# Gated delta rule block: decay factors from broadcast cumulative rows on ScalarE, and both value heads in one VectorE operation

## What was changed

The running sums of g are computed once, before the pipeline, as rows (one per head and chunk), and stored in DRAM. For each item SyncE loads its 8 rows, broadcast to all 128 partitions, into gm (512 KB), and one GpSimd affine_select puts -1e30 where the token of the column comes before that of the partition. ScalarE computes dec as eight exponentials of 128x128, each with a bias per partition: minus the running sum plus the logarithm of beta. The two decay matmuls of an item and the eight GpSimd multiplications are gone. Since dec now holds beta, the scalar that multiplies the products no longer differs between the heads: VectorE makes lt, and pt straight from the PSUM bank, for both heads in one operation per chunk, and kqm is gone. The ScalarE copy us needs no scale, so one operation covers both heads. In VectorE's order all of pt now comes between the two halves of lt; the second half of pt was in the next slot before. The transposes of v for the second head wait for pt, where they waited for kqm.

```diff
+            def load_rows(a):                               # SyncE, once per item
+                need(sp, S["d_ready"], a.n * NU)
+                row = a.half * KH + a.k
+                sp.dma_start(gm[:, :, :].rearrange("p u i -> p (u i)"),
+                             g_scr[row:row + 1, :].to_broadcast([P, NU * C])).then_inc(S["rows_in"], 16)
...
-            def masked_g(a):                                # GpSimd
...
-                    for c in range(NC):
-                        pool.tensor_scalar(gm[:, unit(h, c), :], mask_incl[:, :], scalar_of(a, G_, c, h), 1.0,
-                                           ALU.mult, ALU.mult).then_inc(S["gm_ready"], 1)
+            def mask_rows(a):
+                pool.affine_select(out=gm[:, :, :], in_=gm[:, :, :], compare_op=ALU.is_ge, fill=LOG_MIN,
+                                   base=0, pattern=[[0, NU], [1, C]], channel_multiplier=-1
+                                   )._wait_ge(S["rows_in"], a.n * 16 + 16).then_inc(S["rows_masked"], 1)
...
             def decay(a, h):                                # ScalarE
-                act.activation(dec[:, h * NC:(h + 1) * NC, :], PB[h][:, :].rearrange("p (c i) -> p c i", c=NC), ACT.Exp
-                               )._wait_ge(S["d_done"], a.n * 2 + h + 1).then_inc(S["d_ready"], 1)
+                for c in range(NC):
+                    u = unit(h, c)
+                    act.activation(dec[:, u, :], gm[:, u, :], ACT.Exp, bias=scalar_of(a, LOG_COL, c, h)
+                                   )._wait_ge(S["rows_masked"], a.n + 1).then_inc(S["d_ready"], 1)
...
-                    for h in range(2):
-                        e = NAA + h * NC + j
-                        act.activation(us[:, h, :], X[:, (2 + h) * P:(3 + h) * P], ACT.Copy, scale=sca[c.r][:, e:e + 1]
-                                       ).then_inc(S["u_ready"], 1)
+                    act.activation(us[:, :, :], X[:, 2 * P:4 * P].rearrange("p (h i) -> p h i", h=2), ACT.Copy
+                                   ).then_inc(S["u_ready"], 1)
...
+                for c in range(lo, hi):                     # VectorE, systems(s, lo, hi)
+                    dve.scalar_tensor_tensor(out=both(lt[s.l], c), in0=kkm[:, c, :].unsqueeze(1).to_broadcast([P, 2, C]),
+                                             scalar=nrk2[:, c:c + 1], in1=both(dec, c), op0=ALU.mult, op1=ALU.mult
+                                             ).then_inc(S["lt_ready"], 1)
+            def products(s):
...
                 for c in range(NC):
-                    u, e = unit(h, c), NAA + h * NC + c
-                    dve.scalar_tensor_tensor(out=lt[s.l][:, u, :], in0=kkm[:, c, :], scalar=sca[s.r][:, e:e + 1],
-                                             in1=dec[:, u, :], op0=ALU.mult, op1=ALU.mult).then_inc(S["lt_ready"], 1)
...
+                    dve.scalar_tensor_tensor(out=both(pt[s.r], c),
+                                             in0=PB[1][:, c * C:(c + 1) * C].unsqueeze(1).to_broadcast([P, 2, C]),
+                                             scalar=nrk2[:, c:c + 1], in1=both(dec, c), op0=ALU.mult, op1=ALU.mult
+                                             )._wait_ge(S["kq_done"], s.f + 1).then_inc(S["pt_ready"], 1)
...
                 if s is not None:                           # VectorE's order in a slot
                     solve(s, 15, 16)
+                if a is not None:
+                    systems(a, 0, 2)
                 if full(a):
-                    mask_kq(a)
-                if a is not None:
-                    systems(a, 0)
+                    products(a)
                 if d is not None:
                     state(d, 1)
+                if a is not None:
+                    systems(a, 2, NC)
...
-            def decay(a, h):                                # TensorE, twice per item
-                pe.wait_ge(S["gm_ready"], a.n * NU + (h + 1) * NC)
-                mm(PB[h][:, :], mask_after[:, :], gm[:, h * NC:(h + 1) * NC, :].rearrange("p c i -> p (c i)"),
-                   start=True, stop=True)._wait_ge(S["conv_start"], a.part(2 + h)).then_inc(S["d_done"], 1)
...
             def k_rows(s):
-                pe.wait_ge(S["d_ready"], n * 2 + 2)
+                pe.wait_ge(S["conv_start"], s.part(3))
...
             def v_rows(s, h):
                 elif s.full:
-                    pe.wait_ge(S["kqm_ready"], s.f + 1)
+                    pe.wait_ge(S["pt_ready"], s.f * NC + NC)
```

More of the change, by code:

```diff
@@ L53 @@
 GATE_MIN = 0.25
-BETA, G_, EXP_G, EXP_REST, EXP_ALL = range(5)
-RQ, NK, EGQ, NAA, NAR = 0, NC, 2 * NC, 4 * NC, 6 * NC
+BETA, LOG_COL, EXP_G, EXP_REST, EXP_ALL = range(5)
+RQ, NK, EGQ, NAR = 0, NC, 2 * NC, 4 * NC
 RING = 4
 VEC = (0, 1, 3, 4)
+LOG_MIN = -1e30
 ITEMS = HALVES * KH
@@ L192, in adaln_block @@
         vs = [vs_all[:, r, :, :] for r in range(RING)]
-        sca = [sb(f"sca{r}", [P, 8 * NC]) for r in range(RING)]
+        sca = [sb(f"sca{r}", [P, 6 * NC]) for r in range(RING)]
         lt = [sb(f"lt{l}", [P, NU, C]) for l in range(3)]
@@ L207, in adaln_block @@
         kkm = sb("kkm", [P, NC, C])
-        kqm = sb("kqm", [P, NC, C])
+        g_rows = sb("g_rows", [P, HALVES, C])
         ss = sb("ss", [P, 2 * NC])
         sums = sb("sums", [P, 2 * NC])
-        rk2 = sb("rk2", [P, NC])
+        nss = sb("nss", [P, NC])
+        nrk2 = sb("nrk2", [P, NC])
         solve_tmp = sb("solve_tmp", [NU * NSB, SB * SB // 4 + SB])
@@ L246, in adaln_block @@
         gate_sign = flat(lt[2])[:, 0:2 * D].rearrange("p (g d) -> p g d", g=2)
[L247 to L250, removed]
+        ab = flat(lt[2])[:, 512:512 + 2 * NCC * VH].rearrange("p (s c h) -> p s c h", s=2, c=NCC)
+        ab_abs, ab_exp = (flat(dec)[:, i * 512:i * 512 + 2 * NCC * VH].rearrange("p (s c h) -> p s c h", s=2, c=NCC)
+                          for i in range(2))
+        ab_ln = flat(kkm)[:, 0:2 * NCC * VH].rearrange("p (s c h) -> p s c h", s=2, c=NCC)
         zeros = flat(us_end)
         l_scr = nc.dram_tensor("l_scratch", [NU * NBL, BL * BL], F32, kind="Internal").ap()
+        g_scr = nc.dram_tensor("g_scratch", [HALVES * KH, NU * C], F32, kind="Internal").ap()
         t_scr = nc.dram_tensor("t_scratch", [NU * NBL, BL * BL], F32, kind="Internal").ap()
@@ L323, in _ @@
             sp.wait_ge(S["scratch_zero"], 16)
+            for t in range(HALVES):
+                sp.wait_ge(S["rows_copied"], 1)
+                for c in range(NC):
+                    sp.dma_start(g_scr[t * KH:(t + 1) * KH, :].rearrange("k (h c i) -> c (k h) i", h=2, c=NC)[c],
+                                 g_rows[c * VH:(c + 1) * VH, t, :]).then_inc(S["rows_out"], 16)
+            sp.wait_ge(S["rows_out"], HALVES * NC * 16)
+            sp.wait_ge(S["ht_psum"], HALVES * KD)
+            def load_rows(a):
[3 more added lines that the diff above has]
+                             g_scr[row:row + 1, :].to_broadcast([P, NU * C])).then_inc(S["rows_in"], 16)
+            load_rows(Item(0))
             def diagonal(b):
@@ L372, in slot @@
                     load_wc(s)
+                if a is not None and a.n + 1 < ITEMS:
+                    load_rows(Item(a.n + 1))
                 if a is not None:
@@ L457, in key_norms @@
             def key_norms(s):
-                pool.tensor_tensor(sca[s.r][:, NK:NK + NC], ss[:, NC:2 * NC], plus_half[:, :], ALU.pow
-                                   )._wait_ge(S["ssk_eps"], s.n + 1).then_inc(S["nk_ready"], 1)
+                pool.wait_ge(S["ssk_ready"], s.n * NC + NC)
+                pool.tensor_scalar(ss[:, NC:2 * NC], sums[:, NC:2 * NC], 1.0, EPS_NORM, ALU.mult, ALU.add).then_inc(S["ssk_eps"], 1)
+                pool.wait_ge(S["ssk_eps"], s.n + 1)
+                pool.tensor_tensor(sca[s.r][:, NK:NK + NC], ss[:, NC:2 * NC], plus_half[:, :], ALU.pow).then_inc(S["nk_ready"], 1)
             def query_scalars(s):
@@ L528, in slot @@
                     step(c, 1)
-                if a is not None and a.n + 1 < ITEMS:
-                    masked_g(Item(a.n + 1))
                 if a is not None:
@@ L538, in slot @@
                     gates(d, 0)
-            masked_g(Item(0))
+                if a is not None and a.n + 1 < ITEMS:
+                    mask_rows(Item(a.n + 1))
+            mask_rows(Item(0))
             slots(slot)
@@ L578, in _ @@
             act.wait_ge(S["in_conv"], 16)
+            act.wait_ge(S["col_ready"], 1)
             def evacuate(a, i):
@@ L597, in decay @@
             def decay(a, h):
-                need(act, S["lt_ready"], a.n * NU)
-                need(act, S["pt_ready"], a.f * 2)
-                act.activation(dec[:, h * NC:(h + 1) * NC, :], PB[h][:, :].rearrange("p (c i) -> p c i", c=NC), ACT.Exp
-                               )._wait_ge(S["d_done"], a.n * 2 + h + 1).then_inc(S["d_ready"], 1)
+                need(act, S["lt_ready"], a.n * NC)
+                need(act, S["pt_ready"], a.f * NC)
+                for c in range(NC):
+                    u = unit(h, c)
```

(64 more changed lines are left out.)

46 lines of the change are left out of this document (20 added, 26 removed).

## What the kernel has to compute

```python
beta = sigmoid(b)
g = -exp(A_log) * softplus(a + dt_bias)
q = l2norm(q) / sqrt(128); k = l2norm(k)          # 16 key heads, each used by 2 value heads
def step(state, inp):                              # over 1024 tokens, 32 value heads, all float32
    state = state * exp(g_t)
    kv_pred = k_t @ state
    delta = b_t * (v_t - kv_pred)
    state = state + outer(k_t, delta)
    return state, q_t @ state
```

## Baseline

| What | Value |
|---|---|
| median of 3 runs | 1149.04 us (1148.45 to 1159.68) |
| profiled execution, its own time | 1145.36 us |
| its span, slowest core | 1143.6 us (cores: 1139.0 to 1143.6) |
| PE busy | 1021.6 us (89%) |
| VectorE (DVE) busy | 871.7 us (76%) |
| ScalarE (ACT) busy | 789.5 us (69%) |
| GpSimd (POOL) busy | 431.2 us (38%) |
| chain that ended last, by engine | PE 61%, ACT 17%, DVE 9%, issue 9%, DMA 2% |
| L1248, projection matmuls, of that chain | 16% |
| L1256, matmuls of the decay, of that chain | 3% |
| mean granted TensorE clock of this core | 0.956 of full speed |

### Its profile

One profiled execution on the slowest core, in us unless ns is written; L12 is line 12 of the kernel. 1 busy time (PEld: TensorE's weight loads), 2 busy tenths in 40 slices (PEclk: granted clock), 3 DMA queues, 4 the chain that ended last, 5 costly groups with the idle time before them and its releaser, 6 DMA issues.

```text
span 1143.6 us, 34143 instructions; the slowest of 8 cores (1139.0 to 1143.6 us)
## 1 busy us (share of the span) xinstructions
PE 1021.6 (89%) x11406; PEld 726.0 (63%) x11406; DVE 871.7 (76%) x2607; ACT 789.5 (69%) x2297; POOL 431.2 (38%) x826
## 2 busy tenths in 40 slices
PE   5677899999999999999999999999999999888587
PEld 5333566767666676666666767676766666676345
DVE  2578888888888888888889898988888888532222
ACT  1555778787878787878787877878787878443210
POOL 2332235353443435362625353535344342322200
PEclk9878999999999999999999999999999999788789
DMA  4012121212122121211111212121211211140000
GB/s 142 1 30 54 34 52 32 52 32 53 34 35 52 34 52 34 52 35 41 32 43 34 50 35 53 32 52 30 53 34 36 51 34 34 16 137 20 1 1 19
DMA packets 144828, 47.16 MB, mean 41 GB/s; under 512 B 137328, under 2 KB 137584, under 8 KB 144272
## 3 DMA queue, kind: packets, MB, share of 16 engines
q1 hardware_dynamic: 144512, 44.46, 18.0%
q10 hardware_dynamic: 144, 0.52, 0.1%
HBM read 38.01 MB, written 6.95 MB: 39 GB/s over the span
## 4 chain that ended last, share of the span: by engine, by line
PE 61%; ACT 17%; DVE 9%; issue 9%; DMA 2%; ACTq 1%; POOL 0%; DVEq 0%; SPq 0%; POOLq 0%
PE pb L1248 16%; PE x_ L1437 5%; ACT squares L617 4%; PE x_ L1425 4%; PE y L1329 3%; PE pb L1256 3%; PE j_ L1394 3%; PE j_ L1387 3%; PE x_ L1408 3%; PE v_ L1314 3%; ACT squares L631 2%; PE q_ L1414 2%; ACT us_end L700 2%; PE q_ L1443 2%; ACT squares L712 2%
## 5 line engine op out<-in xcount | busy, mean ns | idle before, releaser
L893 DVE SCALAR_TENSOR_TENSOR cv_th<-raw,conv_par,cv_th 128x512 f32<-128x512 f32 x336 | 253.5, 755 | 21.2 <-ACT cv_th L594 17.3
L1248 PE MATMUL pb<-ht,wa 128*128 128x512 f32 (+1 forms) x512 | 225.7, 565 | 4.0 <-ACT vs L641 4.0
L1248 PEld LDWEIGHTS pb<-ht,wa 128*128 128x128 f32 x512 | 90.6, 197 | 69.0 <-issue 67.5
L1017 DVE SCALAR_TENSOR_TENSOR states<-states,table,x_ 128x128 f32<-128x128 f32 x224 | 67.2, 340 | 76.3 <-PE x_ L1437 75.7
L449 POOL TENSOR_SCALAR gm<-mask_incl,table 128x128 f32<-128x128 f32 x256 | 109.5, 445 | 32.5 <-PE pb L1256 32.5
L966 DVE TENSOR_TENSOR solve_tmp<-blocks,tinv 64x15 f32<-64x15 f32 (+7 forms) x480 | 103.8, 216 | 10.6 <-DMA blocks<-l_scratch 1.7
L969 DVE TENSOR_TENSOR tinv<-tinv,solve_tmp 64x15 f32<-64x15 f32 (+7 forms) x480 | 105.8, 221 | 7.9
L499 POOL TENSOR_TENSOR gt<-ob,sg 128x256 f32<-128x256 f32 x64 | 48.9, 764 | 160.3 <-PE v_ L1324 158.4
L593 ACT ACTIVATE raw<-pb 128x512 f32<-128x512 f32 x112 | 66.6, 595 | 55.2 <-PE pb L1248 54.4
L700 ACT ACTIVATE us_end<-x_,sca 128x128 f32<-128x128 f32 x256 | 79.9, 364 | 33.6 <-PE x_ L1425 32.6
L1437 PE MATMUL x_<-us_end,ktok 128*128 128x256 f32 x256 | 88.4, 428 | 15.6 <-ACT us L706 14.8
(11 more groups left out here) (186 smaller groups left out, 2199.0 us busy)
## 6 DMA issues: line engine op xcount, KB each, us to landing
wa<-w_qkv SPq DMA_DIRECT2D x32, 512.0 KB, 4.5
wc<-w_c SPq DMA_DIRECT2D x16, 512.0 KB, 3.8
l_scratch<-lt SPq DMA_DIRECT2D x128, 32.0 KB, 1.7
t16t<-t_scratch SPq DMA_DIRECT2D x32, 128.0 KB, 2.5
blocks<-l_scratch SPq DMA_DIRECT2D x64, 32.0 KB, 2.2
t_scratch<-tinv SPq DMA_DIRECT2D x64, 32.0 KB, 1.9
cv_th<-w_gu SPq DMA_DIRECT2D x1, 2048.0 KB, 12.2
pt<-x SPq DMA_DIRECT2D x3, 512.0 KB, 10.3
```

What stands on the lines that cost most here:

```text
L893: dve.scalar_tensor_tensor(out=cv[:, i, :], in0=raw[:, i, TAIL - j:TAIL - j + TOK], scalar=conv_par[:, a.k, i, j:j + 1], in1=cv[:, i, :], ...
L1248: last = mm(PB[i % 2][:, 0:tokens.stop - tokens.start], wa[a.p][:, k, i * P:(i + 1) * P], ht[a.half][:, k, tokens], start=(k == 0), stop=( ...
```

## Forecast, written ahead of the run

The limit was taken to pass within each slot from PE to ScalarE, then VectorE in full slots. Gain 1.1 us, loss 1.9: 0.8 lost per pair, 12 to 13 in all, plus 1 to 3 ahead: about 1162 us, range 1128 to 1180.

## On the chip

The kernel now needs 5.9% more time.

The changed kernel takes 1222.55 us in the median (1212.55 to 1258.45) beside 1151.98 us for the kernel before: a ratio of 1.059, with a 95% interval of 1.0536 to 1.0644. The forecast was 1162 us with a range to 1180, so the direction was right and the size far off.

The account below looks back on a forecast made before the run.

Parts of the forecast that it names:

- the row loads and the mask: SyncE's row loads and GpSimd's mask in each slot: claimed to have most of a slot of slack, no cost counted.
- Ahead of the pipeline: Before the pipeline of slots starts: claimed a loss of 1 to 3 us, once.
- The full slot: Slots with a full item, up to the right side: claimed loss 1.9 us, 1.4 on VectorE and 0.5 on ScalarE.
- the shorter work behind the right side: VectorE's work after rn: claimed to fall where PE leads, so its shortening was credited with no gain.
- ScalarE: The decay exponentials: four of 128x128 claimed to take about 1.0 us against 0.5 for one of 512 columns.
- TensorE's gain: Decay matmuls removed from PE, 3.4 us per pair: only part claimed on the path, a gain of 1.1 us.
- The prefix stretch: Prefix slot up to us_end: PE up to 1.7 us earlier but ScalarE becomes the limit; claimed gain 1.1 us.

## Looking back

### Why the prediction was wrong

The changed kernel took 1222.6 us beside 1152.0 us (5.9% slower by the ratio, 5.4 to 6.4); forecast were 1162 us.

**The main cause, and the step that failed.** The forecast said: the row loads and the mask have most of a slot of slack; it put them at nothing. They had none. GpSimd executes its list in order, and the mask of the next item stood at the end of its slot, ahead of the head of the next item's convolution, a short operation for which the taps on VectorE wait. In every second slot SyncE issued the row load behind the load of wc, in one of them at 632.43 us; the mask ended at 638.84, and the taps waited 2.9 us. In the other slots the rows were in time, but the mask ran beside VectorE's solve, right ahead of the right side (rn, for which TensorE waits), and held one operation of it for 1.02 us where it took 0.24 before. Moving the mask alone into the item's own slot took the ratio from 1.059 to 1.035: 2.4 of the 5.9 points, about 27 us. In the traces a pair of slots then took 62.41 us instead of 63.71; 0.68 us of that came where the taps had waited and 0.63 where VectorE had been held. The first three pairs took 15.2 us less. Issuing the row load earlier, with the mask left where it was, gave only 0.9 points, about 10 us: the taps no longer waited, but the mask still held VectorE. A wait put into the kernel before at the same place in GpSimd's list (7.4 us each time, where the changed kernel's were 9.2) cost nothing, since there it ended before VectorE came to the taps. The forecast had asked how long the load takes, not what stands behind the wait in GpSimd's list, nor what runs beside the mask.

**Ahead of the pipeline: too low.** The forecast was 1 to 3 us. ScalarE's first copy of a projection came 5.1 us later than before (47.2 us instead of 42.1), and with the mask moved it came no earlier (47.6). The taps began at 53.06 us instead of 43.38, and at 48.95 with the mask moved, so 4.1 of these 9.7 us were the mask's.

**The full slot: right in direction, too low.** Forecast was a loss of 1.9 us between the last projection of a full slot and the right side, 1.4 of it on VectorE, where lt and pt stand ahead of the right side. The stretch from that projection to the next slot's first took 22.11 us instead of 19.10, a loss of 3.0 us. In the chains lt and pt take 2.83 us where kqm and lt took 1.65: 1.2 us more, near the forecast. Left out were the mask's hold, 0.63 us, and a PSUM bank: pt reads q k^T straight from its bank, and the transposes of v go into the same one, so they, the values and the next projections wait for all four pt (1.57 us, behind lt of 0.47) where they waited for one copy of 0.60. TensorE's own wait there was 1.47 us for pt and 0.19 us for the copy. With the mask moved the stretch was 21.48 us. With the copy put back, and pt and half of lt again behind the right side, it was 19.10 us again. How much of these 2.4 us is the bank's alone is not shown, since that run also undid VectorE's order, and in the trace with the mask moved both ways to the right side end together (VectorE's at 581.22 us, TensorE's at 581.21). With pt first, all lt behind and the transposes later, it stayed at 21.43.

In all, putting the copy back brought between 5 us, by the medians (1190.7 to 1185.2), and 13 us, by the ratios to the kernel before on each run's chip (1.035 to 1.024): the VectorE work moved to the next slot and made a stretch there 2.2 us longer, up to 1.15 of it by the mask's hold. The forecast that the shorter work behind the right side gives nothing back held: that stretch took 8.66 us in both kernels.

**ScalarE: right, a little low.** The forecast was 0.5 us more for each half of an item. Four small exponentials take 1.17 us where one wide one took 0.5. Going back to two wide ones without the bias, with the mask moved, the copy back and an unread matmul in, took the time from 1184.7 to 1168.9 us.

**TensorE's gain: the mechanism right, the size half.** The forecast was that of 3.4 us of matmuls per pair only 1.1 would count. The prefix stretch gained 0.66 us (19.21 to 18.55). In the full slot the second decay matmul had stood in TensorE's wait for ScalarE's minv copy; without it TensorE sat idle for 1.5 us and in the trace with the mask moved was then granted 0.50 of its clock, the lower level of 1.2 GHz, with the key products at 2.04 us instead of 1.11. A matmul that nobody reads, put there, took the mean granted clock from 0.97 to 0.99 between 400 and 900 us, and that kernel from a ratio of 1.035 to one of 1.027, but on another chip and with no shorter span in the profile. With the copy of q k^T back it made no difference (1185.2 and 1184.7 us), so the clock is a small part, if any.

**Not in the forecast: the mask holds VectorE.** In the trace of the changed kernel a tensor_tensor of the solve that overlaps the affine_select ends 0.07 us after it, at the masks of six of seven full slots between 340 and 740 us, and takes 1.0 to 1.15 us instead of about 0.2; in the kernel with the copy back it is 1.36 us on the chain. The eight GpSimd multiplications of before lasted 0.45 us each. The Trainium skill's page "SBUF — State Buffer", section "Who interferes with whom", says that a VectorE instruction with two SBUF inputs contends with a GpSimd instruction that reads SBUF, and that issue order decides which one blocks; the trace of the changed kernel agrees, where the held operation began 0.02 to 0.16 us after the mask. The mask costs something in each place where it was tried. At the end of the full slot it is the 0.63 us above. In the middle of the full slot the four projections there took 13.71 us, and 13.25 with the row load first, where no mask stands at that place; one operation of the solve took 1.43 us there with the mask and 0.38 without. That is 0.46 us for each of 16 pairs, an estimate of 7 us or 0.6%.

**What stays open.** With the mask moved, the copy and the unread matmul in and the exponentials wide, 1.1% is still lost, about 13 us. Two candidates stand, and no run took either away: the mask's hold, and the start, since in the trace of that kernel the first copy of a projection came 6.3 us later than before and the first three pairs took 8.3 us longer.

### What to carry to other kernels

Before calling a load or a mask off the path, look at what stands behind its wait in the list of the engine that waits, and of the queue that issues it; move the consumer, not only the load. Look also at what runs beside it: one long GpSimd operation held short VectorE operations on the path. Merging operations and dropping a copy out of PSUM saves busy time but lengthens the time for which a bank is held; here TensorE's wait for that bank grew from 0.19 to 1.47 us. Removing TensorE work gains nothing where TensorE then waits for the same copy.

### What the runs showed of the hardware

A GpSimd affine_select of 128x1024 (1.09 us) held up a small tensor_tensor of VectorE until its end; with the mask in the item's own slot this happened at nearly every mask. Two timelines of that kernel, VectorE's and GpSimd's:

```profile
618.41 1.43 DVE L1004 TENSOR_TENSOR tinv<-tinv,solve_tmp 64x39 f32<-64x39 f32 x1
```

```profile
618.70 1.09 POOL L466 TENSOR_SCALAR_AFFINE_SELECT gm<-gm 128x1024 f32<-128x1024 f32 x1
```

Both end at 619.8 us. By the record the VectorE operation began 0.3 us ahead of the mask, while a GpSimd copy still ran. With the row load first no mask follows that copy, and the same operation takes 0.38 us (its timeline). The hold goes the other way too: in that kernel nine masks that ran beside VectorE's vt, lt and solve took 2.6 us instead of 1.09 (GpSimd's timeline):

```profile
634.10 0.38 DVE L1005 TENSOR_TENSOR tinv<-tinv,solve_tmp 64x39 f32<-64x39 f32 x1
```

```profile
619.98 2.60 POOL L466 TENSOR_SCALAR_AFFINE_SELECT gm<-gm 128x1024 f32<-128x1024 f32 x1
```
